# Adding the squares of a layer norm on GpSimd in place of VectorE, in a one-layer language-model tower on eight cores

**Profiler page.** How to read it: one execution, slowest core, us unless ns; L and a number is a source line. 1 busy time by engine, 2 the same in 40 slices (tenths; PEclk the granted TensorE clock), 3 DMA queues, 4 the chain that set the end, 5 groups by cost and what they waited for, 6 DMA issues and landing times.

```text
span 135.4 us, 2390 instructions; the slowest of 8 cores (131.5 to 135.4 us)
## 1 busy us (share of the span) xinstructions
PE 108.2 (80%) x780; PEld 70.5 (52%) x780; DVE 108.4 (80%) x323; ACT 100.7 (74%) x162; POOL 40.5 (30%) x40
## 2 busy tenths in 40 slices
PE   0006926993999989979999999799999999999900
PEld 0006924683456344624544667555567758858800
DVE  5004579179959988989999999999968996899982
ACT  3575925698699775999999999598899799955000
POOL 3888888981000210050000049900011000008020
PEclk9999998698569999999999999999999999999995
DMA  4997997554000000000000000999800300000544
GB/s 44 251 270 87 267 209 121 69 68 61 2 0 0 0 2 0 5 0 0 0 0 0 5 0 3 159 164 173 130 3 27 128 5 0 0 5 0 152 157 155
DMA packets 7484, 9.22 MB, mean 68 GB/s; under 512 B 688, under 2 KB 6448, under 8 KB 7344
## 3 DMA queue, kind: packets, MB, share of 16 engines
q0 software_dynamic: 4032, 4.20, 21.2%
q1 hardware_dynamic: 3440, 4.87, 13.3%
HBM read 4.87 MB, written 2.10 MB: 51 GB/s over the span
## 4 chain that ended last, share of the span: by engine, by line
PE 36%; DVE 26%; issue 12%; ACT 9%; DMA 7%; POOL 6%; POOLq 1%; DVEq 1%; SPq 0%; ACTq 0%
PE OX L1114 12%; PE H L1092 9%; PE OX L1057 8%; DMA E<-table,idx 5%; DVE st L583 3%; POOL rs L346 3%; DMA head_b<-head 3%; DVE E L739 3%; PE T L1005 3%; DVE u_lo L763 2%; DVE xn L633 2%; ACT E L507 2%; POOL s_alpha L360 2%; DVE sq L785 2%; PE OX L1072 2%
## 5 line engine op out<-in xcount | busy, mean ns | idle before, releaser
L1092 PE MATMUL H<-x_hi,t 128*128 128x512 f16 x64 | 24.3, 380 | 1.1 <-ACT gf L471 0.8
L1092 PE MATMUL H<-x_lo,t 128*128 128x512 f16 x64 | 24.2, 379 | 0.0
L471 ACT ACTIVATE gf<-H,b_eff 128x512 f32<-128x512 f32 x32 | 21.1, 682 | 4.1 <-PE H L1092 3.1
L763 DVE SCALAR_TENSOR_TENSOR u_lo<-gf,g_s,u_hi 128x512 f16<-128x512 f32 x32 | 22.2, 743 | 1.6 <-ACT u_hi L480 1.6
L1114 PE MATMUL OX<-t,u_lo 128*128 128x258 f16 x96 | 21.7, 272 | 0.0
L1114 PE MATMUL OX<-t,u_hi 128*128 128x258 f16 x96 | 21.7, 274 | 0.0
L480 ACT ACTIVATE u_hi<-gf,g_s 128x512 f16<-128x512 f32 x32 | 21.1, 714 | 0.1
L336 POOL DMA_INDIRECT E<-table,idx x12 | 19.0, 1587 | 3.7 <-issue 3.4
L360 POOL TENSOR_TENSOR s_alpha<-s_low,half 128x4 f32<-128x4 f32 x4 | 4.9, 1238 | 38.1 <-DVE s_low L811 38.1
L491 ACT ACTIVATE sq<-gf 128x1024 f32<-128x1024 f32 (+1 forms) x17 | 16.2, 998 | 0.1
L343 POOL TENSOR_SCALAR rs<-mv 128x4 f32<-128x4 f32 x4 | 1.3, 320 | 45.1 <-DVE mv L588 45.0
(11 more groups left out here) (136 smaller groups left out, 219.1 us busy)
## 6 DMA issues: line engine op xcount, KB each, us to landing
E<-end_bias_b POOLq DMA_DIRECT2D x4, 512.0 KB, 9.8
out<-E SPq DMA_DIRECT2D x3, 512.0 KB, 3.3
sq<-w_l SPq DMA_DIRECT2D x1, 1024.0 KB, 7.5
w_f<-w_l SPq DMA_DIRECT2D x4, 256.0 KB, 5.3
mat<-mats SPq DMA_DIRECT2D x1, 256.0 KB, 7.7
E<-table,idx POOLq DMA_INDIRECT x16, 4.9
rows_b<-rows SPq DMA_DIRECT2D x1, 256.0 KB, 4.2
out<-E SPq DMA_DIRECT2D x1, 256.0 KB, 2.2
```

Of the source, the lines that this page charges most:

```text
L471: nc.scalar.activation(gf[:, m, :], H[m % 2][:, :], ACT.Gelu, scale=1.0 / XS, bias=b1_eff[:, m:m + 1]).then_inc(gelu_done, 1)
L763: nc.vector.scalar_tensor_tensor(u_lo[:, g % 2, m, :], gf[:, m, :], g2_s[:, m:m + 1], u_hi[:, g % 2, m, :], ALU.mult, ALU.subtract).then_i ...
L1092: last = nc.tensor.matmul(H[m % 2][:, :], t1[:, k, m * P:(m + 1) * P], x[:, g % 2, k, :], start=(k == 0 and x is x_hi), stop=(k == KD - 1 ...
```

**Timings so far.**

| | us |
|---|---|
| median of 3 runs | 138.31 (137.62 to 139.3) |
| profiled execution, its own time | 137.15 |
| its span in the trace, slowest core | 135.4 |
| cores in that execution | 131.5 to 135.4 |
| TensorE (PE) busy | 108.2 (80%) |
| VectorE (DVE) busy | 108.4 (80%) |
| ScalarE (ACT) busy | 100.7 (74%) |
| GpSimd (POOL) busy | 40.5 (30%) |

**Task.**

```python
h = weight.T[tokens] + bias                      # (8, 2048, 256)
h = h + attn(layernorm(h))                       # softplus, exp, cumprod, cumsum
x = layernorm(h)
f = layer_norm(x, g1, be1)
f = gelu(f @ ternary(w1).T + b1)                 # 256 -> 1024
f = layer_norm(f, g2, be2)                       # needs the sum of squares of 1024 values
h = h + f @ ternary(w2).T + b2                   # 1024 -> 256
```

**Patch.** The adds of squares move from VectorE to GpSimd. In quads 0 to 2 GpSimd adds the planes 2,3, 4,5 and 6,7 into 0,1, and TensorE sums two planes; in quad 3 it adds only 2,3 and TensorE sums six. The four parts of the second weight wait for the gathers of tiles 6, 8, 10 and 12, where they waited for those of tiles 2, 3, 4 and 5. The lists of calls of all engines are in another order; among other things TensorE starts with 14 matmuls that only keep it busy, the second weight is summed and rounded later, and the gathers go in another order.

```diff
+ADDED = ((2, 4, 6), (2, 4, 6), (2, 4, 6), (2,))
+SUMMED = tuple((0, 1) + tuple(m for m in range(2, KH) if m // 2 * 2 not in pairs) for pairs in ADDED)
+def adds_to(g, m):
+    return sum(len(pairs) for pairs in ADDED[:g]) + (ADDED[g].index(m) + 1 if m in ADDED[g] else len(ADDED[g]))
+def rows_to(g, m):
+    return sum(len(planes) for planes in SUMMED[:g]) + (SUMMED[g].index(m) + 1)
...
             for i in range(W2_PARTS):
-                sp.wait_ge(gathered[2 + i], 16)
+                sp.wait_ge(gathered[6 + 2 * i], 16)
                 sp.dma_start(part(flat(w2_f), i, W2_PARTS), part(w2_l, i, W2_PARTS)).then_inc(w2_in, 16)
...
+            def add_squares(g, m):
+                pool.wait_ge(sq_done, g * KH + (m + 2))
+                if m > 2:
+                    pool.wait_ge(sq_added, adds_to(g, m) - 1)
+                s = sq[:, 0:2, :].rearrange("p a b -> p (a b)")
+                nc.gpsimd.tensor_tensor(s, s, sq[:, m:m + 2, :].rearrange("p a b -> p (a b)"), ALU.add).then_inc(sq_added, 1)
...
-            gather(0); gather(2); gather(3); gather(1); gather(4); gather(5); gather(6); gather(7); gather(10)
-            gather(11); gather(9); gather(14); gather(8); gather(13); gather(12); gather(15)
-            inverse_deviation2(0, 4); inverse_deviation2(4, 4); inverse_deviation2(8, 4); inverse_deviation2(12, 4)
-            add_end(0); add_end(1); add_end(2); add_end(3); hidden_scales(0); hidden_scales(1); hidden_scales(2)
-            hidden_scales(3)
+            gather(2); gather(0); gather(1); gather(3); gather(4); gather(5); gather(6); gather(7); gather(8)
+            gather(10); gather(12); gather(9); gather(11); gather(13); gather(15); gather(14)
+            inverse_deviation2(0, 4); inverse_deviation2(4, 4); add_squares(0, 2); add_squares(0, 4)
+            add_squares(0, 6); inverse_deviation2(8, 4); inverse_deviation2(12, 4); add_end(0); add_end(1)
+            add_end(2); add_end(3); add_squares(1, 2); add_squares(1, 4); add_squares(1, 6); hidden_scales(0)
+            add_squares(2, 2); add_squares(2, 4); add_squares(2, 6); add_squares(3, 2); hidden_scales(1)
+            hidden_scales(2); hidden_scales(3)
...
             def square(g, m, n):
-                if g and 2 <= m < 6:
-                    act.wait_ge(sq_added, (g - 1) * 2 + m // 2)
-                elif g:
-                    act.wait_ge(rows_ps, (g - 1) * 4 + (m + n if m < 2 else m + n - 4))
+                if g:
+                    for i in range(m, m + n):
+                        if i in SUMMED[g - 1]:
+                            act.wait_ge(rows_ps, rows_to(g - 1, i))
+                        elif i % 2 == 0:
+                            act.wait_ge(sq_added, adds_to(g - 1, i))
...
-            def add_squares(g, m):
-
-                dve.wait_ge(sq_done, g * KH + (m + 2))
-                if m > 2:
-                    dve.wait_ge(sq_added, g * 2 + 1)
-                s = sq[:, 0:2, :].rearrange("p a b -> p (a b)")
-                nc.vector.tensor_tensor(s, s, sq[:, m:m + 2, :].rearrange("p a b -> p (a b)"), ALU.add).then_inc(sq_added, 1)
...
-            second_product_last(5); second_product_last(6); second_product_last(7); square_rows(3, 0, 2)
-            square_rows(3, 6, 2)
+            square_rows(3, 0); square_rows(3, 1); square_rows(3, 4); square_rows(3, 5); square_rows(3, 6)
+            square_rows(3, 7)
```

More of the change, by code:

```diff
@@ L53 @@
 NCOLS = COLS["gb"].stop
-HI_ACT = ((0, 0), (0, 5), (0, 2), (0, 1), (0, 4), (0, 6), (0, 3), (1, 2), (1, 1), (0, 7), (1, 4), (1, 0), (1, 3), (1,
-          5), (1, 6), (2, 0), (1, 7), (2, 1), (2, 6), (2, 4), (2, 2), (2, 3), (2, 5), (2, 7), (3, 1), (3, 3), (3, 2),
-          (3, 0), (3, 4), (3, 5), (3, 6), (3, 7))
+HI_ACT = ((0, 0), (0, 2), (0, 4), (0, 1), (0, 3), (0, 6), (0, 5), (1, 0), (1, 1), (0, 7), (1, 2), (1, 3), (1, 4), (1,
+          5), (1, 7), (2, 1), (2, 0), (1, 6), (2, 3), (2, 2), (2, 5), (2, 7), (2, 4), (2, 6), (3, 1), (3, 0), (3, 2),
+          (3, 5), (3, 3), (3, 4), (3, 6), (3, 7))
 HI_DVE = ()
+ADDED = ((2, 4, 6), (2, 4, 6), (2, 4, 6), (2,))
[4 more added lines that the diff above has]
+    return sum(len(planes) for planes in SUMMED[:g]) + (SUMMED[g].index(m) + 1)
 class Unit:
@@ L538, in _ @@
             nc.scalar.preload_act_table_set("natural_log_exp_and_others")
[L540 to L563, removed]
@@ L564, in _ @@
-            square(3, 6, 1); square(3, 7, 1)
+            lay_bias(1); softplus_of_a(0); softplus_of_a(1); lay_bias(2); lay_bias(3); softplus_of_a(2)
+            weight_sums(0); round_weights(0); log_variance1(0, 2); log_variance1(2, 2); log_variance1(4, 2)
+            rough_deviation1(0, 2); rough_deviation1(2, 2); rough_deviation1(4, 2); copy_xt(0); log_variance1(6, 2)
+            rough_deviation1(6, 2); whole_weights(0); copy_xt(1); decay_input(0); soft_abs(0); soft_exp(0)
+            decay_input(1); soft_log(0); soft_abs(1); soft_exp(1); soft_log(1); input_term(0); step_decay(0)
@@ new lines, in _ @@
+            step_decay(1); input_term(1); decay(0); decay(1); log_decay(0); log_decay(1); rough_inverse(0)
+            rough_inverse(1); weight_sums(1); log_variance1(8, 4); log_variance1(12, 2); log_variance1(14, 2)
+            square_decay(0); rough_deviation1(8, 4); rough_deviation1(12, 2); rough_deviation1(14, 2)
+            round_weights(1); normalise1(8, 4); copy_xt(2); copy_xt(3); square_decay(1); whole_weights(1)
+            input_term(2); decay_input(2); soft_abs(2); high_x(0, 0); soft_exp(2); soft_log(2); step_decay(2)
@@ new lines, in _ @@
+            high_x(0, 1); copy_sums(); decay(2); log_decay(2); rough_inverse(2); gelu(0, 0); gelu(0, 1); gelu(0, 2)
+            gelu(0, 3); high_hidden(0, 0); gelu(0, 4); gelu(0, 5); high_x(1, 0); square_decay(2); high_hidden(0, 2)
+            gelu(0, 6); gelu(0, 7); high_x(1, 1); high_hidden(0, 4); high_hidden(0, 1); square(0, 0, 2)
+            square(0, 2, 2); square(0, 4, 2); high_hidden(0, 3); gelu(1, 0); gelu(1, 1); high_hidden(0, 6)
+            square(0, 6, 2); high_hidden(0, 5); gelu(1, 2); gelu(1, 3); high_hidden(1, 0); high_hidden(1, 1)
@@ new lines, in _ @@
+            high_hidden(0, 7); gelu(1, 4); gelu(1, 5); high_hidden(1, 2); high_hidden(1, 3); high_hidden(1, 4)
+            high_x(2, 0); square(1, 0, 2); square(1, 2, 2); square(1, 4, 2); high_x(2, 1); gelu(1, 6); gelu(1, 7)
+            high_hidden(1, 5); square(1, 6, 2); gelu(2, 0); gelu(2, 1); high_hidden(1, 7); gelu(2, 2)
+            high_hidden(2, 1); gelu(2, 3); high_hidden(2, 0); high_hidden(1, 6); high_x(3, 0); high_hidden(2, 3)
+            gelu(2, 4); gelu(2, 5); high_hidden(2, 2); gelu(2, 6); gelu(2, 7); high_hidden(2, 5); high_x(3, 1)
@@ new lines, in _ @@
+            square(2, 0, 2); square(2, 2, 2); high_hidden(2, 7); high_hidden(2, 4); high_hidden(2, 6); gelu(3, 0)
+            gelu(3, 1); high_hidden(3, 1); high_hidden(3, 0); gelu(3, 2); gelu(3, 3); square(2, 4, 2)
+            high_hidden(3, 2); gelu(3, 4); gelu(3, 5); high_hidden(3, 5); square(2, 6, 2); square(3, 0, 2)
+            square(3, 2, 2); high_hidden(3, 3); high_hidden(3, 4); gelu(3, 6); gelu(3, 7); high_hidden(3, 6)
+            high_hidden(3, 7); square(3, 4, 2); square(3, 6, 1); square(3, 7, 1)
@@ L777, in centre @@
                                                bank_of(g, t)[:, 0:D], ALU.mult, ALU.add).then_inc(centred, 1)
-            def add_squares(g, m):
-                dve.wait_ge(sq_done, g * KH + (m + 2))
-                if m > 2:
-                    dve.wait_ge(sq_added, g * 2 + 1)
-                s = sq[:, 0:2, :].rearrange("p a b -> p (a b)")
-                nc.vector.tensor_tensor(s, s, sq[:, m:m + 2, :].rearrange("p a b -> p (a b)"), ALU.add).then_inc(sq_added, 1)
             def turn_squares(g):
-                dve.wait_ge(rows_ps, (g + 1) * 4)
+                dve.wait_ge(rows_ps, rows_to(g, SUMMED[g][-1]))
                 nc.vector.transpose(sq_t[:, g % 2, :], T[1][:, 0:P]).then_inc(sq_turned, 1)
@@ L956, in constants @@
                             nc.vector.tensor_tensor(pick[:, j, :], pick[:, j, :], one, ALU.add).then_inc(pick_done, 1)
[L958 to L976, removed]
@@ L977, in _ @@
-            residual(3); low_x(0, 1); stats2(2); stats2(3); aggregate2(1); correct(2); step_input(2); reciprocal(2)
-            normalise2(1); terms(2); sum_terms(2); carry_terms_low(2); carry_terms_high(2); low_x(1, 0); state_out(2)
-            mask_w2(); end_bias(); low_x(1, 1); low_hidden(0, 0); residual(4); residual(6); add_squares(0, 2)
-            add_squares(0, 4); low_hidden(0, 1); low_hidden(0, 2); low_hidden(0, 3); low_hidden(0, 4); residual(5)
-            residual(7); stats2(4); stats2(5); stats2(6); stats2(7); aggregate2(2); aggregate2(3); low_hidden(0, 5)
@@ L982, in _ @@
-            low_hidden(0, 6); low_hidden(0, 7); normalise2(2); normalise2(3); low_x(2, 0); low_hidden(1, 0)
-            low_hidden(1, 1); turn_squares(0); low_x(2, 1); low_hidden(1, 2); add_squares(1, 2); add_squares(1, 4)
```

(117 more changed lines are left out.)

**Estimate beforehand.** The prediction took first VectorE, then TensorE to bound the feed-forward part. Gains of 1.2 us (gathers), 2.4 us (VectorE) and 1.0 us (TensorE), 4.6 us gross, were halved to 2.3 us net: 136.0 us, range 133.0 to 140.0 us.

**Effect.** Slower: a run takes 14.6% more time than it did.

The changed kernel took 157.28 us (median of 4 runs, 156.53 to 160.75) beside 138.31 us before: 1.146 times as long, 95% interval 1.138 to 1.153. The profiled execution has a span of 154.8 us on its slowest core.

What follows compares the result with a forecast made beforehand.

Steps and rivals of the forecast that it cites:

- What bounds the feed-forward part: VectorE first, then TensorE: Feed-forward part: VectorE busy 19.71 of 20 us from 70 us, then TensorE 19.76 of 20 us from 90 us.
- Half of the 4.6 us gross gain charged for stalls and for ScalarE's squares: Deduction from the summed gains, as ScalarE's squares now wait for GpSimd; it left a net gain of 2.3 us.
- The price of a GpSimd add, at least VectorE's 1.22 us: Adds of squares on GpSimd: at least 1.22 us each, as no row priced one; the skill's factor gave 2.4 us.
- Two adds leave VectorE's stage, 2.4 us: Stage bound by VectorE, 70 to 90 us: two adds of 1.22 us leave it, saving 2.4 us.
- TensorE's column sums, 1.0 us: Column sums of squares: net four planes fewer on TensorE at 0.25 us each, saving 1.0 us.
- The gather on the chain, 1.2 us sooner: Chain gather of 6.17 us: should land nearer the 4.9 us median with the second weight's loads held back.
- The way to slower, about 141 us: Ten GpSimd adds each hold VectorE's two-input operations throughout, at least 12.2 us; about 141 us at twice that; slower: 0.26.

**Why the prediction was wrong.**

The forecast was 136.0 us and faster; the kernel took 157.28 us, 14.6% longer. The main cause is that an add on GpSimd with its operands in SBUF (the core's main memory on the chip) holds VectorE's operations with two inputs in SBUF. In the changed kernel ten such adds of 2.56 us stretched VectorE's rows by 21.2 us (`u_lo`, which makes the low float16 part of a plane, from 22.2 to 39.2 us, the final scaling from 6.6 to 10.8), while they relieved it of 9.8 us. With the adds back on VectorE, all else changed, the kernel took 1.045 times the old time in place of 1.146. With memsets of the same total length in the adds' place it took 1.044. With ten adds that nobody waits for put into the old kernel, it took 1.170 times its time, and with memsets of that length there 137.87 beside 137.2 us. With only the eight old adds moved to GpSimd the old kernel took 1.052 times its time. So GpSimd's being busy costs nothing measurable, and the hold costs this much with no late sum in play. What the later sums cost by themselves was not isolated: with the memsets in the adds' place TensorE waited 4.5 us for the late answers, while VectorE was relieved of all adds.

Point by point:

- **What bounds the feed-forward part: VectorE first, then TensorE.** Right for the kernel before: a stage with VectorE at 19.71 of 20 us has no room for stalls. In the changed kernel VectorE was busy all 10 us of the stretches from 70, 100 and 120 us, where eight of the ten adds lie in whole or in part, TensorE stood idle up to 4.6 us at a time for a `u_lo`, and with such gaps the granted clock fell to between 0.72 and 0.83 over a 10 us stretch (a part of it at 1.2 GHz, 634 ns for a matmul of 379). TensorE was busy for 119.2 us in all, and for 113.9 us with the adds back on VectorE; this adds to what VectorE lost.
- **Half of the 4.6 us gross gain charged for stalls and for ScalarE's squares.** This is the step that failed. The charge of 2.3 us was tied to the expected gain and to nothing in the rows; the stretched rows came to 21.2 us, 2.1 us for each add, because each add held one VectorE operation for about its own length. The Trainium skill (SBUF — State Buffer, Who interferes with whom) states the rule by which it should have been counted: a VectorE instruction with two SBUF inputs contends with a GpSimd instruction that reads SBUF, and not with one that only writes. This case's traces agree on both halves: `u_lo` took 1279 ns in the mean with the adds, and 744 and 742 ns with the memsets. An operation with an input in PSUM (where TensorE's results stand) was not held: with the old kernel's adds alone moved to GpSimd, three of the centring operations `po` ran beside them in 1.26 us, their usual pace.
- **The price of a GpSimd add, at least VectorE's 1.22 us.** As a bound it held and was of little use: 2.56 us was measured. The Trainium skill (GPSIMD Engine Reference, Performance versus the Vector engine) has GpSimd at 1.96 times VectorE for such an add; this trace has 2.10 times in the mean on the squares, where the adds were partly held, and 1.92 times for the shortest of 2.35 us.
- **Two adds leave VectorE's stage, 2.4 us.** They left (a third of the old adds began at 89.12 us, still within the 20 us), and the three adds of the first quad kept three `u_lo` for 7.89 us where they need 2.2 us.
- **TensorE's column sums, 1.0 us.** The planes fell from 16 to 12, but no run prices this alone. In the changed kernel ScalarE stood once for 10.5 us until column sums were done, a wait that the kernel before did not have.
- **The gather on the chain, 1.2 us sooner.** It landed 1.3 us sooner (15.40 for 16.69 us), but the gain was used up before the first GELU, which began at 58.5 us in place of 58.4. The later weight loads by themselves, in the old lists, made the kernel 10.3% slower, because ScalarE waited 16.9 us for them; the prediction had them as a gain alone and left out who needs that weight. The new lists avoided this wait.
- **The way to slower, about 141 us.** The mechanism, each GpSimd add holding VectorE for its whole length, was the right one and was given too small a weight (a chance of 0.26 for slower by over 1%). Its sum was too small as well: it set 12.2 us of hold against 9.8 us removed and let twice the length only cancel the other gains, where twice the length alone is 24 us of hold, 14.6 us more than the adds removed.

About 4.5% stays with the new lists and the new split of planes: with the adds on VectorE the first GELU began at 58.8 us beside 58.4, and the trace was still 5.3 us longer (140.7 for 135.4 us). So the rest of the change was no gain either, where the prediction counted on one. In that trace TensorE was busy for 5.24 of 8 us from 74 us, where it had been busy for all 8, and the granted clock from 82 to 90 us was 0.79 in place of 1.00. TensorE waited there 2.4 us for VectorE's add of squares, and ScalarE once 3.3 us for the column sums; neither wait stands in the kernel before. This points at the place of the sums in the new lists, but no run tried it, and the cause is open. That the kernel with memsets and no adds took the same (1.044) does not settle it, as it waited for late answers instead.

**What to carry to other kernels.**

Before moving an elementwise operation with SBUF operands from VectorE to GpSimd, look for VectorE's operations with two SBUF inputs that will run beside it, and for each GpSimd operation that meets one, charge VectorE with about that GpSimd operation's length; here ten adds of 2.56 us on GpSimd cost 21.2 us of stalls, 2.1 us each, to save adds of 1.22 us. To find whether a stall comes from a port or from a dependency, let the suspected engine do idle work nobody waits for, once reading and once only writing. When a load is moved later, look for the first engine that needs it in order: one call of ScalarE that waits 16.9 us delays everything behind it.

**What the runs showed of the hardware.**

- A GpSimd add holds one VectorE operation with two SBUF inputs, and then that one gets through: in the changed kernel ten adds went with ten stretched operations (eight `u_lo`, two final scalings), and each stretched `u_lo` ended 0.54 to 0.56 us after an add did.
- The longest `u_lo` took 3.84 us in the changed kernel (from 96.30 us) and 4.51 us in the old kernel with ten idle adds (from 92.07 us). Each lies around a single add, of 2.86 and 3.86 us, that began while GpSimd was still issuing transfers of `E`; why these two are longer is not shown.
- GpSimd can be the one that is held: an idle add that began at the same time as an add of squares on VectorE (68.85 and 68.87 us) took 3.46 us in place of 2.34, and VectorE's took its usual 1.22 us.
- GpSimd's memset of 128x512 takes 0.52 to 0.55 us and leaves VectorE's `u_lo` at 742 to 744 ns.
- With the new lists and the adds on VectorE the cores had a mean granted clock of 0.94 to 0.95, where the cores of the kernel before had 0.95 to 0.99.
